# Convolution stage of a transformer tower: four depthwise taps move to VectorE, and the order of the dynamic kernel's taps changes

**Profile.** How to read it: one execution, slowest core, us unless ns; L and a number is a source line. 1 busy time by engine, 2 the same in 40 slices (tenths; PEclk the granted TensorE clock), 3 DMA queues, 4 the chain that set the end, 5 groups by cost and what they waited for, 6 DMA issues and landing times.

```text
span 188.7 us, 3754 instructions; the slowest of 8 cores (184.7 to 188.7 us)
## 1 busy us (share of the span) xinstructions
PE 179.1 (95%) x1415; PEld 156.1 (83%) x1415; DVE 93.6 (50%) x341; ACT 62.4 (33%) x259; POOL 6.6 (3%) x13
## 2 busy tenths in 40 slices
PE   7899999999899999999999799999899999999994
PEld 4568799897679777789899699998688789989983
DVE  2058437669458858647455864555715532011101
ACT  3023027641111012117454446456001026223420
POOL 3000001000000000000000600000002000000000
PEclk9999699999999999889999999999999999999999
DMA  5899999999999996000479995988400000000000
GB/s 154 244 317 318 322 332 343 338 331 344 331 345 347 339 327 252 3 0 0 164 207 275 330 340 156 344 297 287 197 0 3 0 2 3 0 0 3 0 0 11
DMA packets 6137, 35.89 MB, mean 190 GB/s; under 512 B 676, under 2 KB 1128, under 8 KB 5096
## 3 DMA queue, kind: packets, MB, share of 16 engines
q1 hardware_dynamic: 6120, 35.66, 57.2%
HBM read 35.60 MB, written 0.05 MB: 189 GB/s over the span
## 4 chain that ended last, share of the span: by engine, by line
PE 77%; DVE 12%; DMA 3%; ACT 3%; issue 2%; SPq 0%; DVEq 0%; ACTq 0%
PE ps L586 20%; PE ps L553 19%; PE ps L589 12%; PE ps L357 9%; DMA p_tok<-p_tok_dram 3%; PE ps L397 3%; PE ps L352 2%; PE ps L488 2%; PE ps L514 2%; DVE gated L1073 2%; PE ps L433 1%; PE ps L451 1%; PE ps L413 1%; ACT lin L729 1%; ACT gate L729 1%
## 5 line engine op out<-in xcount | busy, mean ns | idle before, releaser
L553 PE MATMUL ps<-ring,actT 128*68 128x192 f32 x244 | 53.0, 328 | 2.4 <-DVE actT L1081 1.9
L586 PEld LDWEIGHTS ps<-xm,ring 128*128 128x128 f32 x392 | 50.9, 191 | 2.4 <-ACT xm L648 0.7
L586 PE MATMUL ps<-xm,ring 128*128 128x68 f32 x392 | 51.4, 269 | 0.0
L357 PE MATMUL ps<-filler 128*128 128x256 bf16 x268 | 37.6, 292 | 1.7 <-POOL filler L785 1.1
L553 PEld LDWEIGHTS ps<-ring,actT 128*68 128x68 f32 x244 | 29.3, 141 | 6.2 <-DVE actT L1081 2.6
L357 PEld LDWEIGHTS ps<-filler 128*128 128x128 bf16 x268 | 27.2, 105 | 8.3 <-DVE mv L841 1.7
L589 PE MATMUL ps<-xlow,ring 128*128 128x136 f32 x196 | 29.8, 284 | 0.0
L589 PEld LDWEIGHTS ps<-xlow,ring 128*128 128x128 f32 x196 | 26.6, 190 | 0.5
L729 ACT ACTIVATE gate<-ps,bias_of 128x68 f32<-128x68 f32 x65 | 15.9, 315 | 23.8 <-PE ps L589 23.7
L1105 DVE SCALAR_TENSOR_TENSOR h<-ps,cw,h 68x192 f32<-68x192 f32 x22 | 9.0, 409 | 26.2 <-PE ps L553 26.2
L729 ACT ACTIVATE lin<-ps,bias_of 128x68 f32<-128x68 f32 x65 | 16.1, 335 | 0.0
(11 more groups left out here) (181 smaller groups left out, 157.5 us busy)
## 6 DMA issues: line engine op xcount, KB each, us to landing
ring<-W_dram SPq DMA_DIRECT2D x24, 864.0 KB, 23.2
ring<-W_dram SPq DMA_DIRECT2D x8, 1152.0 KB, 8.5
p_l<-p_l_dram SPq DMA_DIRECT2D x1, 955.0 KB, 9.7
p_l<-p_l_dram SPq DMA_DIRECT2D x1, 905.0 KB, 28.4
shared<-patches_dram SPq DMA_DIRECT2D x2, 390.0 KB, 4.5
p_l<-p_l_dram SPq DMA_DIRECT2D x1, 595.0 KB, 8.1
ring<-W_dram SPq DMA_DIRECT2D x1, 576.0 KB, 21.3
p_m<-p_m_dram SPq DMA_DIRECT2D x1, 572.0 KB, 9.8
```

The lines of the kernel that those rows point to most:

```text
L357: pe.matmul(ps[:, bank, 0:256], filler[:, 0:128], filler[:, :], start=True, stop=True)
L553: last = pe.matmul(y_of(L, e), actT[:, U % ACT_BUFS, k * T:(k + 1) * T], wd[k], start=(b == 0), stop=(b == m["down"] - 1))
L586: pe.matmul(hid[:, i * T:(i + 1) * T], wu[i], xm[:, :], start=(i == 0), stop=False)
```

**Timings so far.**

| what | value |
|---|---|
| time, median of 3 runs | 190.4 us (190.36 to 192.0) |
| time of the profiled execution | 190.65 us |
| its span on the slowest core | 188.7 us (cores: 184.7 to 188.7) |
| granted clock of the core of 188.7 us | 0.982 |
| granted clock of the core of 184.7 us | 1.000 |
| TensorE busy in the span | 95% |
| VectorE, ScalarE, GpSimd busy | 50%, 33%, 3% |
| chain that ended last | TensorE 77%, VectorE 12% |
| layer norm's first instruction of the convolution, and of the stage behind it | 134.50 us, 150.12 us |
| DMA traffic from 136.7 to 142.0 us | 0 GB/s |

**Computes.**

```python
dw = depthwise_conv(x, dw_w, padding=4)                       # 9 taps, channel by channel
pw = einsum('bhil,hoi->bhol', dw by head, pw_w) + pw_b        # 16x16 in each head
kern = einsum('blhi,hki->blhk', (pw * query) by head, ak_w) + ak_b
w = softmax(kern)                                             # over the 9 taps
v = query @ pt_w.T + pt_b
out[b, l, h, d] = sum_k v[b, l + k - 4, h, d] * w[b, l, h, k] # zero outside the sequence
```

**Modification.** Of the nine depthwise taps, VectorE now sums the first four into a tile `by_tap`, with one multiply and three multiply-adds for each half of the channels. TensorE keeps five taps with folded weights and adds `by_tap` through the plain pointwise weights. The two halves go to PSUM banks 2 and 5. GpSimd folds five taps and has no part in the products any more. The centre tap is multiplied with the weights as they are; for taps 0 and 1 the values are shifted to the query's token instead, by two matmuls that need no softmax, and both are added through the identity. The weights of the other six taps are shifted and copied in two groups (taps 2 and 3, taps 5 to 8). The sum of the weights and its reciprocal come behind the products. Of the 24 fillers here, 5 are left.

```diff
@@ -37,8 +37,9 @@
 HK = HPC * SEQ
 TAPS = 9
 PAD = (TAPS - 1) // 2
-TAPS_V = 6
-WEIGHED_TOGETHER = ((0,), (1,), (2, 3), (4, 5))
+TAPS_V = 4
+CENTRE, AHEAD, BEHIND = 4, (0, 1), ((2, 3), (5, 6), (7, 8))
+BEHIND_GROUPS = ((2, 4), (5, 9))
 LPAD = SEQ + TAPS - 1
 IN_CH = 768 // 128
 EPS = 1e-5
@@ -108,6 +109,7 @@
 
 
 T_BANK, Y_BANK, G_BANK = (4, 5), 6, 7
+CONV_BANKS = (2, 5)
 ATT_BANK = 5
 PT_BANKS, SUM_BANKS = (4, 6), (3, 7)
 X_BANKS = (4, 6)
@@ -204,6 +206,7 @@
         ca = sb("ca", [128, CH, T])
         kexp = sb("kexp", [128, TAPS * HEADS])
         moved = sb("moved", [128, TAPS, HEADS])
+        by_tap = sb("by_tap", [128, CH, T])
         conv = sb("conv", [128, D])
 
         bias_of = sb("bias_of", [128, BIAS_COLS])
@@ -251,7 +254,7 @@
         vt_psum, vt_ready, kern_psum = sem("vt_psum"), sem("vt_ready"), sem("kern_psum")
         kern_sub, kern_exp = sem("kern_sub"), sem("kern_exp")
         moved_psum, moved_ready, shift_psum = sem("moved_psum"), sem("moved_ready"), sem("shift_psum")
-        prod_ready = [sem("prod_vector_ready"), sem("prod_pool_ready")]
+        by_tap_step, prod_ready, ahead_psum = sem("by_tap_step"), sem("prod_ready"), sem("ahead_psum")
 
         r_psum, r_ready = sem("r_psum"), sem("r_ready")
         gate_psum, gate_in, gate_out = sem("gate_psum"), sem("gate_in"), sem("gate_out")
@@ -483,35 +486,45 @@
 
                 pe.wait_ge(folded, CH)
                 pe.wait_ge(x_ready, n + 1)
-                for c in range(CH):
-                    for k in range(TAPS):
-                        last = pe.matmul(ps[0:KC, 2, c * T:(c + 1) * T], fold[0:KC, c, k, :],
-                                         xpad[0:KC, c, :, k:k + SEQ], start=(k == 0), stop=(k == TAPS - 1))
-                last.then_inc(pw_psum, 1)
+                out_of = [ps[0:KC, bank, 0:T] for bank in CONV_BANKS]
+                for c in range(CH):
+                    for k in range(TAPS_V, TAPS):
+                        pe.matmul(out_of[c], fold[0:KC, c, k - TAPS_V, :], xpad[0:KC, c, :, k:k + SEQ],
+                                  start=(k == TAPS_V), stop=False)
+                for c in range(CH):
+
+                    pe.wait_ge(by_tap_step, CH * (TAPS_V - 1) + c + 1)
+                    pe.matmul(out_of[c], v3("pww", CH)[0:KC, c, :], by_tap[0:KC, c, :], start=False,
+                              stop=True).then_inc(pw_psum, 1)
                 pe.wait_ge(x1_ready, X1_TAKEN.index(n) + 1)
                 project(ps[0:T, 4, 0:D], xT, v3("ptw", CH), 0, D, vt_psum)
-                pe.wait_ge(ca_ready, CH)
                 logits = ps[0:T, 3, 0:TAPS * HEADS].rearrange("p (k h) -> p k h", k=TAPS)
                 for c in range(CH):
+                    pe.wait_ge(ca_ready, c + 1)
                     last = pe.matmul(logits[:, :, c * HPC:(c + 1) * HPC], ca[0:KC + 1, c, :],
                                      v3("akw", CH)[0:KC + 1, c, :], start=True, stop=True)
                 last.then_inc(kern_psum, 1)
-                keep_busy(BUSY_SOFT, G_BANK)
+                keep_busy(3, G_BANK)
                 sh = v3("shift", TAPS)
+                pe.wait_ge(vt_ready, 1)
+                for i, k in enumerate(AHEAD):
+
+                    last = pe.matmul(ps[0:T, 6, i * D:(i + 1) * D], sh[0:T, k, :], vtok[0:T, :], start=True, stop=True)
+                last.then_inc(ahead_psum, 1)
+                keep_busy(2, G_BANK)
                 pe.wait_ge(kern_exp, 1)
-                for k in range(TAPS):
-
-                    last = pe.matmul(ps[0:T, 5, k * HEADS:(k + 1) * HEADS], sh[0:T, TAPS - 1 - k, :],
-                                     kexp[0:T, k * HEADS:(k + 1) * HEADS], start=True, stop=True)
-                last.then_inc(moved_psum, 1)
-                keep_busy(BUSY_SOFT, G_BANK)
-                for k in range(TAPS):
-
-                    if k < TAPS_V:
-                        pe.wait_ge(prod_ready[0], 1 + [k in taps for taps in WEIGHED_TOGETHER].index(True))
-                    if k == TAPS_V:
-                        pe.wait_ge(prod_ready[1], 1)
-                    last = pe.matmul(ps[0:T, 2, 0:D], sh[0:T, k, :], prod[0:T, k, :], start=(k == 0), stop=(k == TAPS - 1))
+                for j, (k0, k1) in enumerate(BEHIND_GROUPS):
+                    for k in range(k0, k1):
+
+                        last = pe.matmul(ps[0:T, j, k * HEADS:(k + 1) * HEADS], sh[0:T, TAPS - 1 - k, :],
+                                         kexp[0:T, k * HEADS:(k + 1) * HEADS], start=True, stop=True)
+                    last.then_inc(moved_psum, 1)
+                for j, taps in enumerate(((CENTRE,), AHEAD) + BEHIND):
+                    pe.wait_ge(prod_ready, j + 1)
+                    for k in taps:
+                        aligned = j < 2
+                        last = pe.matmul(ps[0:T, 2, 0:D], ident[0:T, 0:T] if aligned else sh[0:T, k, :], prod[0:T, k, :],
+                                         start=(j == 0), stop=(k == BEHIND[-1][-1]))
                 last.then_inc(shift_psum, 1)
 
             def mixture(L, n):
@@ -688,9 +701,10 @@
                 act_(vtok[0:T, :], ps[0:T, 4, 0:D], ACT.Copy).then_inc(vt_ready, 1)
                 sc_.wait_ge(kern_sub, 1)
                 act_(kexp[0:T, :], kexp[0:T, :], ACT.Exp).then_inc(kern_exp, 1)
-                sc_.wait_ge(moved_psum, 1)
-                act_(moved[0:T, :, :].rearrange("p k h -> p (k h)"), ps[0:T, 5, 0:TAPS * HEADS],
-                     ACT.Copy).then_inc(moved_ready, 1)
+                for j, (k0, k1) in enumerate(BEHIND_GROUPS):
+                    sc_.wait_ge(moved_psum, j + 1)
+                    act_(moved[0:T, k0:k1, :].rearrange("p k h -> p (k h)"), ps[0:T, j, k0 * HEADS:k1 * HEADS],
+                         ACT.Copy).then_inc(moved_ready, 1)
 
             def mixture(L, n):
                 m = MOE[L]
@@ -792,16 +806,10 @@
             pool.wait_ge(packed["p_l3"], 16)
             pool.wait_ge(tok_psum, 1)
             for c in range(CH):
-                pool.tensor_tensor(fold[0:KC, c, :, :], v3("pww", CH)[0:KC, c, :].unsqueeze(1).broadcast_to([KC, TAPS, KC]),
-                                   v3("dww", CH)[0:KC, c, :].unsqueeze(2).broadcast_to([KC, TAPS, KC]),
+                shape = [KC, TAPS - TAPS_V, KC]
+                pool.tensor_tensor(fold[0:KC, c, 0:TAPS - TAPS_V, :], v3("pww", CH)[0:KC, c, :].unsqueeze(1).broadcast_to(shape),
+                                   v3("dww", CH)[0:KC, c, TAPS_V:].unsqueeze(2).broadcast_to(shape),
                                    ALU.mult).then_inc(folded, 1)
-
-            pool.wait_ge(vt_ready, 1)
-            pool.wait_ge(moved_ready, 1)
-            shape = [T, TAPS - TAPS_V, HEADS, HD]
-            pool.tensor_tensor(prod[0:T, TAPS_V:, :].rearrange("p k (h d) -> p k h d", d=HD),
-                               vtok[0:T, :].rearrange("p (h d) -> p h d", d=HD).unsqueeze(1).broadcast_to(shape),
-                               moved[0:T, TAPS_V:, :].unsqueeze(3).broadcast_to(shape), ALU.mult).then_inc(prod_ready[1], 1)
 
 
         @block.vector
@@ -943,10 +951,23 @@
                 layernorm(n)
                 dve.wait_ge(xT_psum, n + 1)
                 dve.tensor_copy(xT[0:KC, :, :], ps[0:KC, 1, 0:CH * T].rearrange("p (c r) -> p c r", c=CH)).then_inc(x1_ready, 1)
-                dve.wait_ge(pw_psum, 1)
+                dve.wait_ge(x_ready, n + 1)
+                for k in range(TAPS_V):
+                    for c in range(CH):
+                        window = xpad[0:KC, c, :, k:k + SEQ]
+                        weight = v3("dww", CH)[0:KC, c, k:k + 1]
+                        to = image_view(by_tap[0:KC, c, :])
+                        if k == 0:
+                            ts(to, window, weight, None, ALU.mult).then_inc(by_tap_step, 1)
+                        else:
+
+                            dve.wait_ge(by_tap_step, CH * (k - 1) + c + 1)
+                            stt(out=to, in0=window, scalar=weight, in1=to, op0=ALU.mult,
+                                op1=ALU.add).then_inc(by_tap_step, 1)
                 dve.wait_ge(x1_ready, X1_TAKEN.index(n) + 1)
                 for c in range(CH):
-                    stt(out=ca[0:KC, c, :], in0=ps[0:KC, 2, c * T:(c + 1) * T], scalar=V["pwb"][0:KC, c:c + 1],
+                    dve.wait_ge(pw_psum, c + 1)
+                    stt(out=ca[0:KC, c, :], in0=ps[0:KC, CONV_BANKS[c], 0:T], scalar=V["pwb"][0:KC, c:c + 1],
                         in1=xT[0:KC, c, :], op0=ALU.add, op1=ALU.mult).then_inc(ca_ready, 1)
                 dve.wait_ge(kern_psum, 1)
                 logits = ps[0:T, 3, 0:TAPS * HEADS]
@@ -954,16 +975,28 @@
                 tt(kexp[0:T, :].rearrange("p (k h) -> p k h", k=TAPS), logits.rearrange("p (k h) -> p k h", k=TAPS),
                    smax[0:T, :].unsqueeze(1).broadcast_to([T, TAPS, HEADS]), ALU.subtract).then_inc(kern_sub, 1)
                 dve.wait_ge(kern_exp, 1)
+                dve.wait_ge(vt_ready, 1)
+
+                def weigh(k0, k1, values, weights):
+
```

(24 more changed lines are left out.)

**Effect.** Run time went down by 2.7%.

| | before | after |
|---|---|---|
| time, median | 190.38 us (189.52 to 192.0, 4 runs) | 185.27 us (184.98 to 185.78, 4 runs) |
| ratio | | 0.9725, 95% interval 0.9656 to 0.9793 |
| span of the slowest core, profiled execution | 188.7 us | 184.0 us |
| convolution stage, layer norm to next layer norm | 15.62 us (15.62 to 15.63 on the 8 cores) | 12.07 us (12.06 to 12.07) |
| expert layer ahead of it: median, longest over the cores | 54.12, 55.36 us | 53.33, 54.06 us |

The stages are cut at the first instruction of each layer norm, on every core. Medians of a kernel are over all its executions, ratios and intervals only over those outside the chip's slower state. The kernel is 5.1 us faster. The convolution gave 3.55 us of it, by the same amount on all eight cores. What is behind it did not move.

What follows compares the result with a forecast made beforehand. It took the changed stretch to be bound by one chain of dependent work. Two convolution parts, 3.2 us together, plus 0.8 us for the fold took 4.0 us off 190.4, giving 186.4; with friction 186.6 us, range 185.2 to 188.2.

Steps and rivals of the forecast that it cites:

- That the stage is a chain and its gain reaches the end: Convolution stage: one chain of dependent work with no DMA under way, so what it gains the kernel's end should gain.
- Twelve of TensorE's 36 convolution passes fewer, 0.85 us: Depthwise convolution: 24 of 36 passes left, 1.1 us less, of which 0.85 us counts because the values' projection ends last.
- Products and shifts, 2.35 us: From the exponential's end to the last shift matmuls, 6.5 us before: products stop waiting for all shifts and GpSimd; 2.35 us.
- that TensorE would bound this piece: Products and shifts: TensorE sets the end, near 146.1 us, while VectorE's products end by about 144.6 us.
- The shorter fold: Expert layer ahead: GpSimd's fold shrinks from 3.24 to about 1.8 us, so TensorE waits less for VectorE; 0.8 us back.
- 0.2 us of friction at new semaphores: Whole kernel: some friction at the new semaphores moves the forecast from 186.4 to 186.6 us.
- The strongest way to fail: With 5 fillers for 24 TensorE pauses, its clock falls, costing 4 us; time stays 190.5 us (within 1%: chance 0.10).

**Why the prediction was off in size, though not in kind.**

The main cause of the measured 5.1 us is that the convolution's serial chain became 3.55 us shorter on every core, from 15.62 to 12.07 us. About 1.5 us more came from GpSimd's shorter fold (its multiplication of the taps into the pointwise weights): the long one held up VectorE, and through it TensorE, in the expert layer ahead. The forecast was 186.6 us, a gain of 3.8 us, with a range from 185.2 to 188.2 us. The measured 185.27 us, 0.9725 of the kernel before, lies at that lower edge; the ratio times 190.4 us is 185.16 us, just outside it. The step that failed is the size of the fold's term, 0.8 us where 1.5 us was measured; the smaller misses point the same way.

- **That the stage is a chain and its gain reaches the end** held. With the stage 3.55 us shorter, the expert layer behind it took 38.62 us, as before.
- **Twelve of TensorE's 36 convolution passes fewer, 0.85 us** was too low. The passes were priced at 1.1 us, less a part that the projection of the values should hide. With the four taps on VectorE and nothing else changed, the stage was 1.15 us shorter. The projection hid nothing: it runs right behind the convolution passes and moved forward with them. It started 3.08 us after the first convolution pass before (137.63 to 140.71 us) and 2.06 us after it in the changed kernel (136.50 to 138.56 us). The logits followed 0.74 us and 0.66 us on. From the first convolution pass to the first of the logits the piece went from 3.82 us to 2.72 us, so the full 1.1 us counted. VectorE's steps were priced at 0.24 us and took 0.20 us.
- **Products and shifts, 2.35 us** was right within 0.2 us: with this part alone the stage was 2.53 us shorter. It was also right that TensorE would bound this piece: it ended 1.7 us after VectorE's last product. Of this, taking GpSimd's three products away and nothing else gave 0.78 us, because VectorE's second product no longer took 1.25 us beside GpSimd's 1.37 us. The remaining 1.75 us belongs to the rest of this part: products from unshifted weights and from values shifted early, weights in two groups, sum and reciprocal behind, fewer fillers. These were not run one by one on top of it. Of the fillers the traces say that they held back the first product by 0.11 us, and the first shift matmul behind it by at most 0.38 us.
- **The shorter fold, 0.8 us** was the largest miss. With it alone the kernel before took 189.24 us against 190.84 us, ratio 0.9921 (0.989 to 0.9952), which is 1.5 us (0.9 to 2.1 us). The mechanism was right, though the fold shrank to about 1.95 us on most cores and not to 1.8 us. The size went wrong because a wait of 1.28 us, read on the slowest core, was marked down to 0.8 us without a reason. The mean over the cores does gain 0.8 us (186.8 to 186.0 us, mean of eight cores, then median of the runs), but the time is that of the slowest core, whose span fell from 188.8 to 187.35 us. The slowest cores are those that had the wait: in the profiled execution of before, the five cores that lost TensorE time at the fold took 187.0 to 188.7 us, and the three that lost none 184.7, 185.5 and 186.2 us. The wait is about 1.05 us of the 2.4 us between the means of the two groups; some 1.1 us of it was there before that layer began. In all six profiled executions with the fold of nine taps, the slowest core was one with a wait of 1.1 to 1.4 us there.
- **0.2 us of friction at new semaphores**: no run shows it. Each part that was run alone gained its price or more.
- **The strongest way to fail**, that few fillers let the clock fall, did not happen, but the danger is real. With the same few fillers in the old order of work the clock fell to 0.50 for some 10 us and the kernel took 194.6 us, 3.7 us more than before; the forecast had put 4 us on it. In the changed kernel the products fill the places of the fillers. From 138 to 146 us TensorE is busy there for at least 1.86 us of every 2 us on the slowest core, and for at least 1.71 us on the others, and the clock stayed at 1.00.

Sum by the runs: 1.15 + 2.53 for the two parts, minus 0.13 for what they share, plus 1.5 for the fold, is 5.05 us; measured 5.1 us. The first three come from the stage's length, which is the same on all cores. The fold's 1.5 us carries an interval from 0.9 to 2.1 us, so that the sum comes so close is in part luck.

**What to carry to other kernels.**

Where the time is the slowest core's, size a wait that only some cores have by its full length and not by its mean, and look at it on every core first. Here waits of 0.8 to 1.3 us on five of eight cores, 0.65 us as the mean of all, were worth 1.5 us (0.9 to 2.1 us). Work for GpSimd that looks free, since its engine is idle and its result is needed much later, can cost TensorE time when it runs beside VectorE instructions that feed TensorE; here it did so on the cores where it held two of them ahead of the same tile. Fillers could go here only where real work took their place; change the order first, then cut them, and read the granted clock afterwards.

**What the runs showed of the hardware that was not expected.**

- Giving VectorE half as many taps again made it faster: nine taps in 2.23 us alone, six taps in 2.53 us beside a GpSimd instruction of 1.37 us.
- The cut of 19 fillers, about 2.3 us of TensorE time by their 0.12 us each, cost 3.7 us when nothing replaced them, though no single wait of TensorE before the fall was over 0.7 us on the slowest core, and the lower clock outlasted the stage: the next expert layer took 39.69 us in place of 38.62 us.
- A wait of 1.39 us amid otherwise full work was once followed by 3.4 us at the lower clock, on one core of eight. Waits of 1.39 to 1.45 us at the same place in three other kernels were not. What decides it stays open.
